# Two narrow attentions: score tiles computed a second time with keys in the rows, instead of turning the probabilities

### Which function is being tuned?

```python
# first: 16 query heads, 4 key heads, window of 128
window = (j <= i) & (j >= i - WINDOW)
scores = jnp.einsum('bhqd,bhkd->bhqk', q, k) * (1.0 / math.sqrt(D))
...
w = jax.nn.softmax(scores, axis=-1)
out = jnp.einsum('bhqk,bhkd->bhqd', w, v)
...
# second: 32 query heads (two groups of 16), 16 key heads, causal
scores = jnp.where(causal, scores, jnp.finfo(scores.dtype).min)
p = jax.nn.softmax(scores, axis=-1)
y = jnp.einsum('bhqk,bhkd->bhqd', p, v2)
y1, y2 = (y[:, :H], y[:, H:])
y = y1 - lam * y2
```

### What was edited?

Tiles now go by one sequence of steps, written out without loops. Step s scores tile s (queries in the rows) only for the maximum. The negated maxima of a GROUP of tiles (8 or 16) are turned together, split in two parts, and copied by DMA as two more rows of the queries; the keys have ones in those rows. LEAD steps later (14 or 22) the tile is scored again with its keys in the rows, so that the score comes out with the maximum taken off and already turned. ScalarE takes the exponential, VectorE copies its high part, GpSimd takes the low part, and 5 steps later the output product runs as two matmuls on a strip of high values, low values and a column of ones, for up to three heads at 40 rows each in one bank. The outputs, their low part and the sums are copied from there by DMA to their rows; sums are spread through DRAM, inverted by VectorE and multiplied in by GpSimd once per half.

```diff
-    NP = BATCH * HALF
-    SDEEP, PDEEP, HDEEP = 4, 8, 2
-    PB, SB, TB, OB = 0, 1, 5, 7
+    EDEEP, PDEEP, TDEEP = 4, 7, 3
+    PB, SB, TB, OB = 0, 1, 3, 6
+    TRIO, PITCH = 3, 40
     STRIP = P
-    ZEROS = P - W
+    ZEROS = PITCH * (TRIO - 1)
     QUAD = 2 * W
     PAIRS = SLOTS // 2
+    QUERIES = BATCH if shape.keys_each else 2 * BATCH
+
+    GROUP = 2 * TILES * TPB
+    LEAD, PV = GROUP + 6, 5
+    AHEAD, PLACED, SPLIT = (26, 10, 14) if shape.keys_each else (12, 8, 10)
...
+            grown = st.sb("grown", [P, EDEEP, SEQ])
+            pt_hi = st.sb("pt_hi", [P, PDEEP, SEQ], F32R)
+            pt_lo = st.sb("pt_lo", [P, PDEEP, SEQ], F32R)
+            shift = st.sb("shift", [P, 2, GROUP])
+            m_hi = st.sb("m_hi", [GROUP, 2, P], F32R)
+            m_lo = st.sb("m_lo", [GROUP, 2, P], F32R)
...
+            QUERY_MOVES, KEY_MOVES = 3 * PAIRS + 1, 2 * SLOTS
+            MOVES = QUERY_MOVES * TILES + (KEY_MOVES if shape.keys_each else 0)
+            STEPS = ALL_TILES + LEAD + PV + 10
...
+            def queries_of(j):
+
+                return (shape.last_query(j) + 1 - j) * P
+
+            def place_of(n):
+
+                u, h, i = tile(n)
+                s, r = h // TILES, h % TILES
+                return u % BATCH, s, r, u % QUERIES, i
+
+            def s_use(n):
+
+                return n + max(0, (n - 2) // GROUP)
+
+            def m_use(g):
+
+                return GROUP * (g + 1) + 2 + g
+
...
                     for s in range(SLOTS):
-                        for part, src in enumerate((kh, kl)):
-                            row = 2 * QUAD * part + QUAD * (s % 2)
-                            sp.dma_start(keys_in[row:row + QUAD, s, cols].bitcast(F32),
-                                         src[QUAD * s:QUAD * (s + 1)].bitcast(F32)).then_inc(to, 16)
-
-                def move_queries(b, j, to):
-                    cols = slice(b * SEQ, (b + 1) * SEQ)
+                        a = s % 2
+                        sp.dma_start(keys_in[QUAD * a:QUAD * (a + 1), s, cols].bitcast(F32),
+                                     kh[QUAD * s:QUAD * (s + 1)].bitcast(F32)).then_inc(to, 16)
+                        sp.dma_start(keys_in[2 * QUAD + W * a:2 * QUAD + W * (a + 1), s, cols].bitcast(F32),
+                                     kl[QUAD * s:QUAD * s + W].bitcast(F32)).then_inc(to, 16)
+
+                def move_queries(u, j):
+                    to = u % QUERIES
                     for pair in range(PAIRS):
-                        for twice in range(2):
-                            sp.dma_start(queries_in[2 * QUAD * twice:2 * QUAD * (twice + 1), pair, j, cols].bitcast(F32),
-                                         q[2 * QUAD * pair:2 * QUAD * (pair + 1), j, :].bitcast(F32)).then_inc(to, 16)
-
-                def place(turn, b):
-
+                        base = 2 * QUAD * pair
+                        sp.dma_start(queries_in[0:2 * QUAD, pair, j, to, :].bitcast(F32),
+                                     q[base:base + 2 * QUAD, j, :].bitcast(F32)).then_inc(placed, 16)
+                        for a in range(2):
+                            sp.dma_start(queries_in[2 * QUAD + W * a:2 * QUAD + W * (a + 1), pair, j, to, :].bitcast(F32),
+                                         q[base + QUAD * a:base + QUAD * a + W, j, :].bitcast(F32)).then_inc(placed, 16)
+                    sp.dma_start(queries_in[3 * QUAD:3 * QUAD + 4, :, j, to, :].bitcast(F32),
+                                 core.zeros[:, :, :]).then_inc(placed, 16)
+
...
+                def place_shifts(g):
+
+                    sp.wait_ge(m_ready, g + 1)
+                    for k in range(GROUP // TPB):
+                        b, s, r, to, _ = place_of(GROUP * g + TPB * k)
+                        for part, m in enumerate((m_hi, m_lo)):
+                            line = 3 * QUAD + 2 * (s % 2) + part
+                            sp.dma_start(queries_in[line:line + 1, s // 2, r, to, :].bitcast(F32),
+                                         m[TPB * k:TPB * (k + 1), g % 2, :].bitcast(F32)).then_inc(m_placed[g % 2], 16)
+
+                def move_outputs(w):
+
+                    u = w // BANDS
+                    sp.wait_ge(o_saved, w + 1)
+                    if u and w % BANDS == 0:
+                        sp.wait_ge(combined, u)
+                    first = y[:, u // BATCH, u % BATCH * SEQ:(u % BATCH + 1) * SEQ]
+                    for h in band_heads(w):
+                        at = PITCH * (h % TRIO)
+                        rows = slice(W * h, W * (h + 1))
+                        sp.dma_start(first[rows], o[at:at + W, w % 2, :]).then_inc(o_moved[w % 2], 16)
+                        sp.dma_start(rest[rows, :], o[at + W:at + 2 * W, w % 2, :]).then_inc(o_moved[w % 2], 16)
+                        sp.dma_start(core.totals[h:h + 1, :], o[at + 2 * W:at + 2 * W + 1, w % 2, :]).then_inc(o_moved[w % 2], 16)
+
+                def spread_sums(u):
+
+                    for w in (BANDS * (u + 1) - 2, BANDS * (u + 1) - 1):
+                        sp.wait_ge(o_moved[w % 2], 16 * moves_until(w))
+                    sp.dma_start(sums[:, :], core.totals[0:HEADS, :].unsqueeze(1).to_broadcast([HEADS, W, SEQ])).then_inc(sums_in, 16)
+
+                sp.wait_ge(padded, 2)
+                sp.dma_start(core.zeros[:, :, :], queries_in[0:4, :, 0, 0, :].bitcast(F32)).then_inc(zeros_out, 16)
+                sp.wait_ge(zeros_out, 16)
                 for b in range(PRE):
                     sp.wait_ge(ready, b + 1)
-                    move_keys(b, keys_placed[b])
-                for b in range(BATCH):
-                    place(0, b)
-                with sp.Fori(1, TURNS) as turn:
-                    for b in range(BATCH):
-                        place(turn, b)
+                    move_keys(b, keys_placed)
+                place(0)
+                for s in range(STEPS):
+                    for u in range(1, HALVES):
+                        if s == HALF * u - PLACED:
+                            place(u)
+                    for g in range(ALL_TILES // GROUP):
+                        if s == GROUP * (g + 1) + 3:
+                            place_shifts(g)
+                    for w in range(BANDS * HALVES):
+                        if s == band_last(w) + LEAD + PV + 2:
+                            move_outputs(w)
+                        if s == band_last(w) + LEAD + PV + 3 and w % BANDS == BANDS - 1:
+                            spread_sums(w // BANDS)
 
             @block.gpsimd
...
+                def low(n):
+
+                    keep = queries_of(tile(n)[2])
+                    pool.wait_ge(pt_hi_ready, n + 1)
+                    G.tensor_tensor(pt_lo[:, n % PDEEP, 0:keep], grown[:, n % EDEEP, 0:keep],
+                                    pt_hi[:, n % PDEEP, 0:keep].bitcast(F32), ALU.subtract).then_inc(pt_ready, 1)
+
+                def combine(u):
+
+                    for w in (BANDS * (u + 1) - 2, BANDS * (u + 1) - 1):
+                        pool.wait_ge(o_moved[w % 2], 16 * moves_until(w))
+                    whole = y[:, u // BATCH, u % BATCH * SEQ:(u % BATCH + 1) * SEQ]
+                    G.tensor_tensor(whole, whole, rest[:, :], ALU.add).then_inc(added, 1)
+                    pool.wait_ge(added, u + 1)
+                    pool.wait_ge(inverted, u + 1)
+                    G.tensor_tensor(whole, whole, sums[:, :], ALU.mult).then_inc(combined, 1)
+
...
+                def exponent(n):
+                    keep = queries_of(tile(n)[2])
+                    act.wait_ge(st_done, n + 1)
+                    if n >= EDEEP:
+                        act.wait_ge(pt_ready, n - EDEEP + 1)
+                    nc.scalar.activation(grown[:, n % EDEEP, 0:keep], ps[:, TB + n % TDEEP, 0:keep], ACT.Exp).then_inc(grown_ready, 1)
+
+                def high_shift(g):
+                    act.wait_ge(m_turned, g + 1)
+                    if g >= 2:
+                        act.wait_ge(m_placed[g % 2], 16 * 2 * (GROUP // TPB) * (g // 2))
+                    nc.scalar.activation(m_hi[:, g % 2, :], ps[0:GROUP, SB + m_use(g) % 2, 0:P], ACT.Identity).then_inc(m_hi_ready, 1)
+
+                def save_output(w):
+                    act.wait_ge(pv_done, band_last(w) + 1)
+                    if w >= 2:
+                        act.wait_ge(o_moved[w % 2], 16 * moves_until(w - 2))
+                    nc.scalar.activation(o[:, w % 2, :], ps[:, OB + w % 2, :], ACT.Identity).then_inc(o_saved, 1)
 
...
+                def high(n):
+                    keep = queries_of(tile(n)[2])
+                    dve.wait_ge(grown_ready, n + 1)
+                    if n >= PDEEP:
+                        dve.wait_ge(pv_done, n - PDEEP + 1)
+                    V.tensor_copy(pt_hi[:, n % PDEEP, 0:keep], grown[:, n % EDEEP, 0:keep]).then_inc(pt_hi_ready, 1)
+
+                def invert(u):
+                    dve.wait_ge(sums_in, 16 * (u + 1))
+                    V.reciprocal(sums[:, :], sums[:, :]).then_inc(inverted, 1)
 
...
```

(190 more changed lines are left out.)

225 lines of the change are left out of this document (106 added, 119 removed).

### What did one profiled run look like?

The page is one execution under the profiler, slowest core; times in us unless marked ns, Lnnn a source line. Parts: engine busy times, 40 slices in busy tenths (PEclk is TensorE's granted clock), DMA queues, the critical chain, the costliest instruction groups (busy, mean ns, idle before and its releaser), DMA issues. The chain is left out here.

```text
span 2400.7 us, 40406 instructions
## 1 busy us (share of the span) xinstructions
PE 1972.9 (82%) x12109; PEld 1644.2 (68%) x12109; DVE 1425.2 (59%) x4016; ACT 1167.3 (49%) x3316; POOL 735.7 (31%) x947
## 2 busy tenths in 40 slices
PE   2689998796588689999598599999987668888976
PEld 1568876695477668878498488788775447777763
DVE  6767776313478567776412566666655347777873
ACT  1245554121278235555221577777763237766751
POOL 0344443231155054444132000000012024544531
PEclk9689999798699689999799799999998779999998
DMA  0200000795111200000597100000000111111101
GB/s 25 97 1 1 1 1 3 276 331 178 36 28 27 97 1 1 1 1 1 198 327 242 37 14 13 13 20 28 0 27 0 47 44 36 28 41 39 29 1 42
DMA packets 103196, 140.15 MB, mean 58 GB/s; under 512 B 14022, under 2 KB 65772, under 8 KB 102508
## 3 DMA queue, kind: packets, MB, share of 16 engines
q1 hardware_dynamic: 96428, 123.90, 16.6%
q0 software_dynamic: 4416, 12.06, 1.4%
q10 hardware_dynamic: 2176, 2.10, 0.3%
HBM read 108.93 MB, written 11.27 MB: 50 GB/s over the span
## 5 line engine op out<-in xcount | busy, mean ns | idle before, releaser
L1870 POOL TENSOR_TENSOR prob<-prob,share 128x256 f32<-128x256 f32 (+3 forms) x384 | 253.8, 666 | 284.8 <-DVE share L2005 279.9
L845 POOL TENSOR_TENSOR prob<-prob,share 128x128 f32<-128x128 f32 (+3 forms) x256 | 184.3, 720 | 271.7 <-DVE share L899 270.9
L940 ACT ACTIVATE pt_hi<-ps 128x128 fp32r<-128x128 f32 (+3 forms) x256 | 112.1, 438 | 217.9 <-PE ps L994 217.5
L1917 ACT ACTIVATE prob<-ps,shift 128x256 f32<-128x256 f32 (+3 forms) x384 | 192.0, 500 | 47.1 <-DVE shift L1998 40.6
L2013 DVE TENSOR_TENSOR pt_lo<-ps,pt_hi 128x256 fp32r<-128x256 f32 (+3 forms) x384 | 173.9, 453 | 64.7 <-ACT pt_hi L1928 55.3
L1928 ACT ACTIVATE pt_hi<-ps 128x256 fp32r<-128x256 f32 (+3 forms) x384 | 157.9, 411 | 98.1 <-PE ps L2092 95.4
L892 DVE TENSOR_REDUCE shift<-ps 128x1 f32<-128x128 f32 (+3 forms) x256 | 125.1, 489 | 129.8 <-PE ps L986 123.9
L2092 PE MATMUL ps<-ident,prob 128*128 128x128 f32 x864 | 164.5, 282 | 40.3 <-DVE pt_lo L2013 30.2
L1998 DVE TENSOR_REDUCE shift<-ps 128x1 f32<-128x256 f32 (+3 forms) x384 | 172.4, 449 | 35.0 <-PE ps L2082 34.5
L984 PE MATMUL ps<-kt,qt 128*128 128x128 f32 (+3 forms) x512 | 185.0, 444 | 0.3 <-ACT prob L931 0.2
L1536 PE MATMUL ps<-xt,up 128*128 128x128 f32 x1472 | 175.3, 278 | 0.0
(11 more groups left out here) (451 smaller groups left out, 5516.6 us busy)
## 6 DMA issues: line engine op xcount, KB each, us to landing
up<-in_L_ffn_w SPq DMA_DIRECT2D x92, 512.0 KB, 6.0
dn<-in_L_ffn_w SPq DMA_DIRECT2D x46, 512.0 KB, 5.1
queries_in<-u SPq DMA_DIRECT2D x96, 128.0 KB, 2.3
keys_in<-u SPq DMA_DIRECT2D x80, 64.0 KB, 2.0
wq<-in_L_ffn_wq SPq DMA_DIRECT2D x2, 2048.0 KB
wo<-in_L_ffn_wo SPq DMA_DIRECT2D x2, 2048.0 KB, 15.6
given<-rows SPq DMA_DIRECT2D x4, 1024.0 KB
back<-made SPq DMA_DIRECT2D x8, 256.0 KB, 4.8
```

Of the source, the lines that this page charges most:

```text
L845: nc.gpsimd.tensor_tensor(prob[:, d, 0:keys(n)], prob[:, d, 0:keys(n)], share[:, d, :].to_broadcast([P, keys(n)]), ALU.mult).then_inc(p_no ...
L1870: nc.gpsimd.tensor_tensor(prob[:, d, 0:keys], prob[:, d, 0:keys], share[:, d, :].to_broadcast([P, keys]), ALU.mult).then_inc(p_normed, 1)
L1917: nc.scalar.activation(prob[:, n % PDEEP, 0:keys], ps[:, SB + n % SDEEP, 0:keys], ACT.Exp, bias=shift[:, n % SDEEP, :], accum_out=total[:, ...
```

### What were the times without the change?

| what | value |
|---|---|
| median of 3 runs | 2397.42 us (2395.88 to 2402.93) |
| the profiled execution: time, span | 2402.48 us, 2400.7 us |
| TensorE matmul busy | 1972.9 us (82%) |
| VectorE busy | 1425.2 us (59%) |
| ScalarE busy | 1167.3 us (49%) |
| GpSimd busy | 735.7 us (31%) |
| first attention's tiles | from 646.6 us on |
| second attention's tiles | most of 1985 to 2320 us |
| copies of keys and queries on SyncE's queue, issue to landing | 2.0 and 2.3 us |
| TensorE's weight loads for turning, second attention, idle with no wait in the profile ("issue") | 16.5 us, 15 times |

### Faster or slower?

The kernel now needs 11.7% more time.

The changed kernel takes 2681.99 us (median; 2674.77 to 2682.96) against 2399.19 us: a ratio of 1.1172, 95% interval 1.1145 to 1.1199, or 283 us more. By landmarks in the two traces the first attention (first of its values saved to the start of its output projection's split) goes from 179.1 to 294.4 us (605.6 to 784.7, and 602.2 to 896.6) and the second (last of its values saved to the last of those splits) from 401.1 to 571.7 (1926.7 to 2327.8, and 2034.0 to 2605.7). The rest of the program does not move by more than 6 us.

A forecast was written before the change was run, and what follows sets the result against it. TensorE was taken as the bound before, SyncE's copy queue after. Losses of 20 and 32 us in the two attentions, plus 10 us more per attention, less 15 us, gave plus 57 us: 2455 us, range 2380 to 2530.

The forecast's parts named there:

- TensorE gets 39 us less work in the second attention and some 8 us less in the first: Both attentions: turnings and output products replaced by a second score and mask product, saving TensorE 39 and some 8 us.
- A copy costs 0.64 us of SyncE's queue, 63 of them 40 us a half: SyncE's ordered queue, second attention: 63 copies a half at 0.64 us, 40.3 us of issuing, so the queue becomes the bound.
- the way to a faster kernel that the prediction named: SyncE's queue: copies of one to sixteen rows issue in half the time, queue stays hidden, 2375 us; chance of faster 0.18.
- a half was taken to last as long as its copies and 3 us more: Each attention's halves: 43.5 us against 41 and 21 against 17, over eight halves 20 and 32 us lost.
- 3 us of stall per half on top of the queue: Either attention: maxima, needed three steps after being asked for, come behind output or key copies, stalling 3 us per half.
- VectorE is off the path: Both attentions: TensorE bounds; VectorE, busy 250.5 of 335 and 89.2 of 115 us, does not set the pace alone.
- A PSUM read leaves the other engines, so they get lighter: Both attentions: accumulator reads, shares and a PSUM read leave engines other than TensorE, off the path; no gain sized.
- 10 us more at the ends of each attention, less 15 for loops: Filling ones, zeros and last outputs cost 10 us more per attention; idle weight loads, some at loop turns, return 15 for both.
- the 15 us for the loops: Both attentions: of 16.5 us that weight loads idle without a wait, some at loop turns, 15 us counted as saved.

### Why was the prediction wrong?

The forecast was slower, 2455 us with a range up to 2530; measured are 2682. The direction and the place were right, the size was 57 us forecast and 283 measured.

The main cause is waiting for small copies that come late. The change sends a tile's maxima, outputs and sums through DMA, in one ordered queue on SyncE together with keys and queries, and TensorE stands at its ends. With the maxima's copies left out, outputs and keys issued from ScalarE's queue, the sums inverted six steps later and the first attention's second scoring four steps later, the kernel took 2544.2 us: 138 of the 283 us were this, with the clock that these waits cost. (It leaves the maxima out of the second score, so its values differ; it shows what their copies cost.) In the trace of the changed kernel TensorE waits 176 us in the second attention where it waited 51, with 63 us for keys, 31 for the copied maxima, and 66 behind VectorE, which itself waits for a copy of the sums. The second cause, shown with the first one away, is that VectorE's and GpSimd's passes exclude each other: 56 us more went with GpSimd's subtractions, to 2488.0 us.

Step by step:

- *TensorE gets 39 us less work in the second attention and some 8 us less in the first.* Right for the second: busy time times clock, an estimate summed over slices of 4 us, fell from 306 to 269 us. In the first it did not fall (112 and 117 us). But in neither was it any longer what sets the time.
- *A copy costs 0.64 us of SyncE's queue, 63 of them 40 us a half.* Right: 39 copies took 23.9 us in a row, 0.61 each, and those of one row were no cheaper, so the way to a faster kernel that the prediction named, copies of few rows issued in half the time, was closed. But a half was taken to last as long as its copies and 3 us more, 43.3 us (put at 43.5), and it lasted 60 us (480 us for eight); in the first attention it was put at 21 us and lasted 25 (202 us for eight).
- *3 us of stall per half on top of the queue.* This is the step that failed. The sum over a half hides that 39 of its 63 copies have to be issued between the steps 19 and 32 of a half (a step scores one tile, a half has 32), and issuing them takes 24 us. TensorE waited 7.9 us a half for keys, 3.8 for the copied maxima and 8.2 behind VectorE: some 20 us in place of 3.
- *VectorE is off the path.* Wrong. It works in order, and it was given an instruction that waits for a chain of copies: at one border of two halves 5.8 us of standing and 3.35 us of inversion, and TensorE, with two score banks, stopped with it. Moving the inversion six steps later alone brought 46 us.
- *The clock was not in the sum.* After two pauses of 8 us, with 3 us of work between them, the granted clock of the next 8 us was 0.54, which is its lower level of 1.2 GHz, and 0.97 after that. Over the second attention it fell from 0.95 to 0.75, which costs about 62 us of busy time there (an estimate from the two traces). So the waits cost more than their own length.
- *A PSUM read leaves the other engines, so they get lighter.* Right for ScalarE alone (254 us busy before, 139 after in the second attention); VectorE went from 269 to 302 us and GpSimd from 182 to 240. The high half of the exponentials is now a VectorE copy from SBUF to SBUF, and this copy and GpSimd's subtraction exclude each other: 384 columns took 1105 ns with subtractions and 409 without. Taking the subtractions away gave 56 us where few copies were late, but only 23 us in the changed kernel itself, as the time went into other waits. The Trainium skill, page "SBUF — State Buffer", section "SBUF: two separate sides", says that VectorE and GpSimd share one pair of ports as an exclusive lock: of a GpSimd operation and a VectorE operation in a two-port mode, the one that starts first holds it for its whole instruction. The trace agrees: a copy of 384 columns that began 0.04 us after a GpSimd subtraction of 1.28 us lasted 1.46 us and ended 0.22 us after it. In the kernel before VectorE's counterpart, the low part, read PSUM and one tile of SBUF; it took 690 ns for 512 columns in the mean and never over 693, with GpSimd busy half of the time.
- *10 us more at the ends of each attention, less 15 for loops.* Too small. From the values saved (the first of them in the first attention, the last in the second) to the first score it is 49.3 us instead of 41.0 in the first attention and 42.5 instead of 34.8 in the second; at the end TensorE waits 17.0 and 17.2 us instead of 3.4 and 4.5. That makes 22 and 20 us. Whether the 15 us for the loops came back was not isolated.

With most waits for copies and the subtractions gone, 84 us are left (ratio 1.0361). Some 53 are at the ends of the attentions: in that kernel the final waits are 26.4 and 19.8 us against 3.4 and 4.5, and the first scores come 8 and 6 us later. The others were not isolated: 12.4 us of waiting for query copies in the second attention, VectorE's waits for the sums (46.9 us in all) and its inversions of 3.35 us, two score banks in place of four, and a clock of 0.87 are all still in it.

### What carries over to other kernels?

A queue's total time per round of work is a lower bound and says nothing of lateness: write down at which step each copy is asked for, at which step it is needed, and what stands ahead of it in the same queue. Never put an instruction that waits for a chain of copies into an in-order engine that also feeds the critical one, before the data have had time to land. When TensorE has less work but pauses more, its clock can take the gain back; and a copy moved from PSUM to SBUF on VectorE should be checked against what GpSimd does at that moment.

### What did the runs show of the hardware?

- A copy between places in SBUF cost SyncE's queue about 0.6 us at every size here: 0.57 to 0.64 us for one row of 2 KB, 0.50 to 0.59 for 64 rows (128 KB). A copy of one row of sums to DRAM took 0.42 us.
- VectorE's inversion of 128 x 512 numbers took 3.35 us, and of 64 x 512 as well, five times as long as its maximum over 512 columns (0.69 us).
- VectorE's SBUF copy of 512 columns took 416 ns with GpSimd idle, less than the maximum over 384 columns (548 ns, from PSUM). A strip copy of 256 columns, 0.28 us alone, took 1.35 us beside a GpSimd product of 1.39 us.
- Causes do not add: the subtractions were worth 23 us with late copies and 56 with most of the lateness gone.
